# The input's turn to columns moved into the count stage of a graph-network kernel, and the wait for that stage's last stores moved to the first layer's reads

## The chip, the cores and the metric

The kernel runs on one core of a Trainium2 chip. The metric is the device time of one execution in microseconds (us); lower is better. The kernel is compared with the same kernel after one change.

## What is computed

Four graph layers run over 3125 nodes with 128 features and 103125 edges, each followed by a residual and a layer norm. The part that matters here is the first (`L0`), cut to its core:

```
def _gat_forward(x, src, dst, W, a_src, a_dst, b):       # three times, N = 3125 nodes, 128 features
    z = x
    for l in range(3):
        h = z @ W[l]
        e = leaky_relu((h @ a_src[l])[src] + (h @ a_dst[l])[dst], 0.2)
        p = exp(e - segment_max(e, dst)[dst])
        alpha = p / segment_sum(p, dst)[dst]
        z = segment_sum(alpha[:, None] * h[src], dst) + b[l]
        z = relu((z - mean(z)) * rsqrt(var(z) + EPS))
    return z
...
x = layernorm(x + L0(x, edges)); x = layernorm(x + L1(x, edges)); x = layernorm(x + L2(...)); x = layernorm(x + L3(...))
```

## The kernel before

Nodes are laid out as 25 blocks of 125 (`NB`, `P`). Edges are never gathered one by one. A first stage, `count_edges`, turns the edge list into dense tables: for each pair (source node, destination node) the number of edges, once for each of three edge types and once for all types together. They are written to memory in fp16 as `counts` and `counts_all`, one slab of 128 x 3200 entries per table for each of the 25 blocks. Every later layer reads these slabs back and uses them as matmul operands, with a mask on them.

The program is a series of blocks. In a block each engine has its own instruction list; at the end of a block all five engines meet (each runs a DRAIN and a semaphore step, POOL releases them). `nc.cleanup_on_exit()` adds, at its end, a clearing of the semaphores that its body used and one more meeting.

`count_edges` loops over 25 blocks `i`. DVE builds one-hot tiles (L334, L339), TensorE multiplies them into PSUM banks 0 to 4 (L384), ScalarE moves the result into the SBUF tile `stage` (L438; three slots, used in turn). TensorE adds the three edge types up with an identity matmul into banks 5 and 6 (`add_up`, L370) and ScalarE moves that sum into `total` (L427; two slots). The last fifth of block `i`'s sum is taken in the pass of block `i+1`; for the last block it stands behind the loop (`add_up(NB, 0, own=False)` on TensorE and `move_total(NB, 0)` on ScalarE). POOL then adds the self loops on the diagonal (L322, three operations on `stage` and one on `total`), and SP issues four stores, three from `stage` (L453) and one from `total` (L455). Each store adds 16 to the semaphore `stored`, which starts at 64 * STAGES. SP's last instruction of the stage is the line

```
sp.wait_ge(stored, 64 * NB + 64 * STAGES)
```

that is, SP waits until the last store has landed in memory, and the meeting at the block's end waits for SP. DVE and TensorE have two versions of the loop, of which one runs (`If`/`Else` on the value `wide`); the branch over the other version is the line L376 on TensorE.

Behind the meeting and the clearing stands a block of its own, `turn_to_columns` with tag `t0`: 25 fp32 transposes on TensorE (L468) bring the input `x` (rows) into PSUM banks 0 to 6, four blocks to a bank, and DVE (L482, even banks) and ScalarE (L488, odd banks) copy them into `zT`, the input as columns.

Then three times `layer_one` and `batch_norm`. `layer_one` projects `zT` on TensorE, 25 blocks (L714), then 7 matmuls for the attention addends (L974). Before the first table can be used DVE and ScalarE work out maxima, exponentials and the value tiles. SP issues five reads of `counts_all` into `ct` at the block's start (L829), and further ones in the loop. ScalarE makes a mask (L845), DVE multiplies it with `ct` into `sel` (L902) and makes the rest `ct - sel` (L908); TensorE multiplies `sel` with the value tiles (L990 clears a bank, L994). The tiles `ct`, `sel` and `tmp` are allocated in `layer_one`, the result `z` around it. `hx`, `num` and others lie where the count stage's tiles were; so nothing of `layer_one` may run before the stage's stores have read `stage` and `total`.

## Time and profile before

| what | value |
|---|---|
| three runs | 2629.78 us median (2629.09 to 2636.94) |
| the profiled execution, its own time | 2629.96 us |
| span of that execution, first to last instruction | 2628.2 us |
| instructions | 89600 |
| busy share of the span | PE 82%, DVE 80%, ACT 69%, POOL 3% |
| mean granted TensorE clock | 0.914 |
| edges counted (stage `count_edges`), about | 61 to 475 us |
| first layer's TensorE work begins | 481.87 us |

The profile gives all times from the start of the span. "Idle before" behind a row is the time in which the engine stood still before that row, and what ended it. Engine names with a q (SPq, PEldq, POOLq) are an engine's sequencer: DMA issues, branches, drains, semaphore steps. The granted clock is a share of full speed: 1.00 is 2.4 GHz, 0.50 is 1.2 GHz.

### The profile page before, as it was taken

To read this page: it belongs to the slowest core of one execution; us is meant where nothing else is said; L and a number is where in the kernel's file an instruction comes from. 1 tells how busy PE (TensorE), PEld (TensorE's weight loads), DVE (VectorE), ACT (ScalarE), POOL (GpSimd) and SP (SyncE) were. 2 spreads that over 40 slices of the span, in tenths; PEclk is the share of its full clock that TensorE was granted. 3 is DMA by queue.
4 is the path that set the end of the run, shared out by engine and by line. 5 is a ranking of instruction groups with operands and counts; after the bars stand their busy time and mean duration, and the time that the engine had idled before them with its cause. 6 is when DMAs were issued, how large, how long until landed. Compare 5 with 4: busy or idle time off the path is not lost. (4 is left out here: it accounts for less than half of the span.)

```text
span 2628.2 us, 89600 instructions
## 1 busy us (share of the span) xinstructions
PE 2149.9 (82%) x34184; PEld 1898.2 (72%) x34184; DVE 2095.8 (80%) x4406; ACT 1814.1 (69%) x3002; POOL 70.4 (3%) x140
## 2 busy tenths in 40 slices
PE   3999999699699798594968999779996899758736
PEld 3655555599698797593967899679995899748624
DVE  6999999687877877516169999799997999957963
ACT  5899999566665775202048999599986999647522
POOL 2111111000000000000000000000000000000000
PEclk8999999799899899697988999899998999979868
DMA  4345554442342341271812331133312333025200
GB/s 103 150 200 211 218 218 202 151 137 77 102 141 73 126 138 50 77 235 63 250 63 72 99 115 55 64 90 113 98 41 86 98 108 98 16 88 162 62 0 25
DMA packets 178864, 293.99 MB, mean 112 GB/s; under 512 B 6383, under 2 KB 158834, under 8 KB 178590
## 3 DMA queue, kind: packets, MB, share of 16 engines
q1 hardware_dynamic: 177802, 288.86, 33.4%
q8 instruction: 211, 3.46, 0.6%
q0 software_dynamic: 800, 1.26, 0.2%
q14 instruction: 51, 0.42, 0.1%
HBM read 205.62 MB, written 84.47 MB: 110 GB/s over the span
## 5 line engine op out<-in xcount | busy, mean ns | idle before, releaser
L438 ACT ACTIVATE stage<-ps 125x375 f32 x625 | 314.2, 604 | 39.3 <-PE ps L384 34.9
L339 DVE TENSOR_SCALAR col<-iota_col,window_col 125x376 bf16<-125x376 f16 x1250 | 311.0, 325 | 4.3 <-PE ps L384 4.3
L384 PE MATMUL ps<-col,lo 125*125 125x375 bf16 x1250 | 290.8, 345 | 17.7 <-DVE col L339 17.4
L1079 ACT ACTIVATE r1msk<-r1ad,r1thr 125x640 f16 (+1 forms) x360 | 260.1, 814 | 1.1 <-DVE r1sel L1127 1.1
L1079 ACT ACTIVATE r0msk<-r0ad,r0thr 125x640 f16 (+1 forms) x360 | 260.0, 826 | 0.1
L1079 ACT ACTIVATE r2msk<-r2ad,r2thr 125x640 f16 (+1 forms) x360 | 260.0, 813 | 0.0
L1239 PE MATMUL ps<-r1mv,r1sel 125*128 125x66 f16 x5000 | 245.6, 197 | 12.7 <-DVE r1sel L1127 10.4
L1239 PE MATMUL ps<-r0mv,r0sel 125*128 125x66 f16 x5000 | 247.0, 197 | 8.1 <-DVE r0sel L1127 8.1
L1239 PE MATMUL ps<-r2mv,r2sel 125*128 125x66 f16 x5000 | 245.6, 197 | 9.2 <-DVE r2sel L1127 9.2
L1239 PEld LDWEIGHTS ps<-r1mv,r1sel 125*128 125x128 f16 x5000 | 228.8, 101 | 18.5 <-DVE r1sel L1127 10.2
L384 PEld LDWEIGHTS ps<-col,lo 125*125 125x125 bf16 x1250 | 136.9, 139 | 144.8 <-DVE col L339 141.6
L1239 PEld LDWEIGHTS ps<-r0mv,r0sel 125*128 125x128 f16 x5000 | 230.1, 101 | 13.5 <-DVE r0sel L1127 7.7
L1239 PEld LDWEIGHTS ps<-r2mv,r2sel 125*128 125x128 f16 x5000 | 228.7, 100 | 13.9 <-DVE r2sel L1127 7.8
L1243 PE MATMUL ps<-r0mv,r0ct 125*128 125x132 f16 x1250 | 182.9, 230 | 1.4 <-issue 1.4
L1243 PE MATMUL ps<-r2mv,r2ct 125*128 125x132 f16 x1250 | 181.7, 229 | 0.7 <-issue 0.7
L1335 PE MATMUL ps<-parts,ct 125*128 125x128 f16 x2500 | 152.4, 223 | 36.1 <-DVEq L1344 33.3
L1243 PE MATMUL ps<-r1mv,r1ct 125*128 125x132 f16 x1250 | 181.7, 229 | 0.0
L1335 PEld LDWEIGHTS ps<-parts,ct 125*128 125x128 f16 x2500 | 145.2, 100 | 43.3 <-DVEq L1344 33.7
L994 PE MATMUL ps<-g0mv,g0sel 125*128 125x130 f16 x2500 | 148.7, 220 | 1.1 <-DVE g0sel L908 1.1
L994 PE MATMUL ps<-g1mv,g1sel 125*128 125x130 f16 x2500 | 148.5, 220 | 1.1 <-DVE g1sel L908 1.1
L994 PE MATMUL ps<-g2mv,g2sel 125*128 125x130 f16 x2500 | 148.3, 220 | 1.2 <-DVE g2sel L908 1.2
L994 PEld LDWEIGHTS ps<-g0mv,g0sel 125*128 125x128 f16 x2500 | 146.1, 98 | 2.1 <-issue 1.0
(552 smaller groups left out, 4450.6 us busy)
## 6 DMA issues: line engine op xcount, KB each, us to landing
counts<-stage SPq DMA_DIRECT2D x75, 800.0 KB, 4.8
ct<-counts_all SPq DMA_DIRECT2D x75, 800.0 KB, 4.6
counts_all<-total SPq DMA_DIRECT2D x25, 800.0 KB, 7.3
g0ct<-counts_all SPq DMA_DIRECT2D x25, 800.0 KB, 4.6
g1ct<-counts_all SPq DMA_DIRECT2D x25, 800.0 KB, 4.6
g2ct<-counts_all SPq DMA_DIRECT2D x25, 800.0 KB, 4.6
r0ct<-counts SPq DMA_DIRECT2D x25, 800.0 KB, 5.4
r1ct<-counts SPq DMA_DIRECT2D x25, 800.0 KB, 5.9
```

The source lines that it names most:

```text
L339: ins = v.tensor_scalar(col1[:, b % OHS * WIN + w], K.iota_col[:], K.window_col[:, bass.ds(i * (P // DG) + b, 1), w], None, ALU.is_equal)
L384: ins = pe.matmul(K.ps[0:P, s, 0:GW], lo1[:, b, 0:P, w], col1[:, s * WIN + w, 0:GW], start=(w == 0), stop=(w == WIN - 1))
L438: act.activation(dst.rearrange("p a r h d -> p (a r h) d"), K.ps[0:P, b % OHS, 0:GW].rearrange("p (x d) -> p x d", d=DG), ACT.Copy).then_i ...
L994: ins = pe.matmul(K.ps[:, b, a * F:(a + 1) * F], sel[:, s % 5, a, b], Q.mv[:, s, (2 * p + a) * F:(2 * p + a + 1) * F], start=False, stop=F ...
L1079: act.activation(msk[:, s % 5, n], ad[:, bass.ds(g % 2, 1), h] .rearrange("p a (b d) -> p (a b) d", d=PAD), ACT.Sigmoid, bias=Q.thr[:, 1, ...
L1239: pe.matmul(K.ps[:, b, 2 * h * F:2 * (h + 1) * F], sel[:, s % 5, h, b], vs[:, (h * 2 + p) * 2 * F:(h * 2 + p + 1) * 2 * F], start=False, s ...
L1243: ins = pe.matmul(K.ps[:, b, 0:2 * HF].rearrange("p (h a f) -> p h a f", h=H, a=2)[:, :, 1], ct[0:P, s // 5, b, s % 5], vs[:, (4 + p) * HF ...
L1335: ins = pe.matmul(K.ps[:, b, 0:D], ct[0:P, s // 5, b, s % 5], parts[:, s, p], start=(s == 0 and p == 0), stop=(s == NB - 1 and p == 1))
```

## The change

1. The 25 transposes of `x` move from the block `t0` into `count_edges`, behind `add_up(NB, 0, own=False)`; from block 20 on (banks 5 and 6) they wait until ScalarE has moved the last sum out. The copies into `zT` follow the loop on DVE and stand behind `move_total(NB, 0)` on ScalarE. The block `t0` and its meeting are gone.
2. SP no longer waits for the stores at the end of `count_edges`. The semaphore `stored` lives outside (`K.stored`), and SP waits for the same value in the first layer's block, ahead of its five reads.
3. `stage` and `total` stay allocated until the three layers are done. In the first layer `ct`, `sel` and `tmp` are views of `stage`, and `z` is a view of `total`; all other tiles of the layer lie beside them.

```
@@ count_edges
+        stored = K.stored
+        def columns_of(eng, bank):
+
+            eng.wait_ge(turned, min(4 * bank + 4, NB))
+            w = min(4 * P, N - 4 * P * bank)
+            return K.zT[:, 4 * P * bank:4 * P * bank + w], K.ps[:, bank, 0:w]
...
+                for bank in range(0, 7, 2):
+                    v.tensor_copy(*columns_of(v, bank))
...
                 add_up(NB, 0, own=False)
+                for n in range(NB):
+                    if n == 4 * OHS:
+
+                        pe.wait_ge(moved, 5 * NB + 2)
+                    pe.transpose(K.ps[:, n // 4, (n % 4) * P:(n % 4 + 1) * P], K.x[:, n], K.ident[0:P, 0:P]
+                                 ).then_inc(turned, 1)
...
                 move_total(NB, 0)
+                for bank in range(1, 7, 2):
+                    act.activation(*columns_of(act, bank), ACT.Copy)
...
-                sp.wait_ge(stored, 64 * NB + 64 * STAGES)
@@ layer_one
-        ct = sb("ct", [ROWS, 5, 5, 5, PAD], F16)
+        if behind_stores:
+            room = K.stage[:].rearrange("p a r h d -> p (a r h d)")
+            ct = room[:, 0:125 * PAD].rearrange("p (c b s d) -> p c b s d", c=5, b=5, s=5)
+            sel = room[0:P, 125 * PAD:175 * PAD].rearrange("p (s a b d) -> p s a b d", s=5, a=2, b=5)
+            tmp = room[0:P, 175 * PAD:175 * PAD + 10 * F].bitcast(F32).rearrange("p (b f) -> p b f", f=F)
+        else:
+            ct = sb("ct", [ROWS, 5, 5, 5, PAD], F16)
+            sel = sb("sel", [P, 5, 2, 5, PAD], F16)
+            tmp = sb("tmp", [P, 5, F], F32)
...
+                if behind_stores:
+                    sp.wait_ge(K.stored, 64 * NB + 64 * STAGES)
                 for c in range(5):
                     sp.dma_start(ct[:, c], counts[:, 0:5, 5 * c:5 * c + 5]).then_inc(landed[c], 16)
@@ build
+        K.stored = S("stored")
+        c0 = ctx.enter_context(ExitStack())
+        K.stage = c0.enter_context(nc.sbuf_tensor("stage", [ROWS, STAGES, R, NB, PAD], F16))
+        K.total = c0.enter_context(nc.sbuf_tensor("total", [ROWS, 2, NB, PAD], F16))
...
-        turn_to_columns(nc, K, "t0", K.x, K.zT)
...
-            with nc.cleanup_on_exit(), nc.sbuf_tensor(tag + "z", [P, NB, D], F32) as z:
-                layer_one(nc, K, tag, l, K.counts_all, z, degree=(l == 0))
+            with nc.cleanup_on_exit(), ExitStack() as c2:
+                if l == 0:
+                    z = K.total[0:P].rearrange("p a h d -> p (a h d)").bitcast(F32).rearrange("p (b f) -> p b f", f=D)
+                else:
+                    z = c2.enter_context(nc.sbuf_tensor(tag + "z", [P, NB, D], F32))[:]
+                layer_one(nc, K, tag, l, K.counts_all, z, degree=(l == 0), behind_stores=(l == 0))
                 batch_norm(nc, K, tag + "b", K.zT, K.zT, relu=True, rows=z, bias=col("b0", l))
+            c0.close()
```

Two places show how the instructions stand. The first is TensorE at the end of the count stage (the branch is the one over the unused loop; an UNCONDITIONAL_BRANCH pair such as L312 and L465 stands at the end of a block and the start of the next). Before:

```order
L389 UNCONDITIONAL_BRANCH
L370 MATMUL ps<-stage,ident 125x325 x3
L370 MATMUL ps<-stage,ident 125x300 x3
L312 UNCONDITIONAL_BRANCH
L465 UNCONDITIONAL_BRANCH
L468 MATMUL ps<-ident,x 128x125 x25
L464 UNCONDITIONAL_BRANCH
L968 UNCONDITIONAL_BRANCH
L714 MATMUL ps<-wext,zT 125x130 x25
```

and in the changed kernel:

```order
L398 UNCONDITIONAL_BRANCH
L379 MATMUL ps<-stage,ident 125x325 x3
L379 MATMUL ps<-stage,ident 125x300 x3
L428 MATMUL ps<-ident,x 128x125 x25
L319 UNCONDITIONAL_BRANCH
L992 UNCONDITIONAL_BRANCH
L730 MATMUL ps<-wext,zT 125x130 x25
```

The transposes stand directly behind the last sums, and one block boundary lies between them and the projection where two lay.

The second place is SP at the same boundary, with the semaphores that an instruction waits for (`count_stored` is `stored`). Before:

```order
L455 DMA counts_all<-total 128x3200
L448 REGISTER_ALU
L448 COMPARE_AND_BRANCH
L312 UNCONDITIONAL_BRANCH [waits count_stored]
L826 UNCONDITIONAL_BRANCH [waits barrier_Pool_Activation_PE_DVE_SP_release]
L829 DMA g0ct<-counts_all 128x5x640 x5
```

and in the changed kernel, where `ct` has the name of the tile it lies on, `stage`:

```order
L472 DMA counts_all<-total 128x3200
L465 REGISTER_ALU
L465 COMPARE_AND_BRANCH
L319 UNCONDITIONAL_BRANCH
L848 UNCONDITIONAL_BRANCH [waits barrier_Pool_Activation_PE_DVE_SP_release]
L853 DMA stage<-counts_all 128x5x640 [waits stored]
L853 DMA stage<-counts_all 128x5x640 x4
```

The wait has moved from the instruction that ends SP's part of the count stage to the first read of the layer.

## Rows read from the trace of the kernel before

**Rows 1.** Timeline, 452 to 512 us: start, length, engine, line, operation, [idle before].

```profile
460.58 1.79 PE L370 MATMUL ps<-stage,ident 125*125 125x325 f16 x6 [3.50 <-issue]
463.57 1.18 POOL L322 TENSOR_TENSOR stage<-stage,ident 125x125 f16 x3 [15.27 <-ACT total L427]
465.48 2.04 SPq L453 DMA_DIRECT2D counts<-stage  x3
467.76 1.06 SPq L455 DMA_DIRECT2D counts_all<-total  x1
475.82 5.24 PE L468 MATMUL ps<-ident,x 125*128 125x125 f32 x25 [13.44 <-PEq L1621]
...
480.99 0.59 ACT L488 ACTIVATE zT<-ps 128x500 f32<-128x500 f32 x1 [0.98 <-PE ps L468]
481.87 5.78 PE L714 MATMUL ps<-wext,zT 128*125 128x130 f32 x50 [0.81 <-PEq L464]
...
497.35 0.49 DVE L902 TENSOR_TENSOR g0sel<-g0msk,g0ct 125x640 f16<-125x640 f16 x1 [0.89 <-ACT g0msk L845]
...
499.18 0.38 PE L990 MATMUL ps<-zeros 125*128 125x260 bf16 x1 [6.28 <-issue]
```

**Rows 2.** Waits of SP's queue, 440 to 500 us: total, times, longest.

```profile
SPq L312 <- DMA counts_all<-total: 5.7, 1, 5.7
```

**Rows 3.** Sequencer entries of lines L448, L312, L1621: min/median/max ns, start.

```profile
L448 SPq COMPARE_BRANCH  x1: 40/40/40, 468.9 to 468.9; - x1
...
L312 SPq DRAIN  x1: 7/7/7, 474.9 to 474.9; - x1
...
L1621 PEldq EVENT_SEMAPHORE  x1: 51/51/51, 475.7 to 475.7; - x1
```

**Rows 4.** SP's drains at line L1267 (count three), and the reads ahead of them.

```profile
L1267 SPq DRAIN  x3: 124/124/128, 1094.7 to 2342.1; - x3
...
DMA to landing us min/median/max: 4.5/8.1/11.4
```

**Rows 5.** Windows of TensorE: us, busy, granted clock, DMA share, GB/s.

```profile
460.00:463.00 3.00, 1.79 (x6) 0.54 0.03 8
475.50:481.50 6.00, 5.24 (x25) 0.56 0.00 0
481.87:487.87 6.00, 6.00 (x51) 1.00 0.82 262
...
1360.70:1361.43 0.73, 0.00 (x1) 0.95 0.00 0
1361.43:1362.43 1.00, 1.00 (x4) 0.50 0.01 3
```

**Rows 6.** Timeline of TensorE at the second and third layer's start.

```profile
674.77 7.70 PE L714 MATMUL ps<-wext,zT 128*125 128x130 f32 x50 [8.38 <-PEq L1640]
...
693.85 0.38 PE L990 MATMUL ps<-zeros 125*128 125x260 bf16 x1 [6.14 <-issue]
...
863.55 7.18 PE L714 MATMUL ps<-wext,zT 128*125 128x130 f32 x50 [7.01 <-PEq L1640]
...
882.12 0.38 PE L990 MATMUL ps<-zeros 125*128 125x260 bf16 x1 [6.14 <-issue]
```

**Rows 7.** The first of the layer's reads (L829): issue, and time to landing.

```profile
L829 SPq DMA_DIRECT2D g0ct<-counts_all x1: 402/402/402, 481.8 to 481.8; - x1
...
DMA to landing us min/median/max: 6.1/6.1/6.1
```

**Rows 8.** Timeline of POOL, the pass before the last.

```profile
446.20 1.71 POOL L322 TENSOR_TENSOR stage<-stage,ident 125x125 f16 x3 [13.61 <-ACT total L427]
```

**Rows 9.** TensorE's branch over the unused loop (L376), in ns.

```profile
L376 PEldq COMPARE_BRANCH  x1: 3667/3667/3667, 456.7 to 456.7; - x1
```

**Rows 10.** DVE in the first layer: a group, busy us, mean ns, idle before; one fp32 row.

```profile
L902 DVE TENSOR_TENSOR g0sel<-g0msk,g0ct 125x640 f16<-125x640 f16 x125 | 61.4, 491 | 19.5 <-PE ps L994 17.3 <-ACT g0msk L845 1.5 <-issue 0.3
...
491.47 0.82 DVE L776 TENSOR_TENSOR g0val<-g0hx,g0u 125x640 f32<-125x640 f32 x1
```

More of the change, by code:

```diff
@@ L308, in count_edges @@
         lo_wide = lo1[:].rearrange("p s l w -> p (s l w)")[:, 0:SLOTS * PAD].rearrange("p (s l) -> p s l", l=PAD)
-        (hot, counted, taken, summed, stored, diag, wide_hot, wide_used, moved) = (
-            S("count_" + n) for n in ("hot", "counted", "taken", "summed", "stored", "diag",
-                                      "wide_hot", "wide_used", "moved"))
+        (hot, counted, taken, summed, diag, wide_hot, wide_used, moved, turned) = (
+            S("count_" + n) for n in ("hot", "counted", "taken", "summed", "diag",
+                                      "wide_hot", "wide_used", "moved", "turned"))
+        stored = K.stored
[3 more added lines that the diff above has]
+            return K.zT[:, 4 * P * bank:4 * P * bank + w], K.ps[:, bank, 0:w]
         with nc.Block() as block:
@@ L787, in layer_one @@
 @phase
-def layer_one(nc, K, S, tag, k, counts, z, degree=False):
+def layer_one(nc, K, S, tag, k, counts, z, degree=False, behind_stores=False):
     F, AHEAD = D + 2, 3
@@ L805, in layer_one @@
         msk = sb("msk", [P, 5, 5, PAD], F16)
-        sel = sb("sel", [P, 5, 2, 5, PAD], F16)
-        tmp = sb("tmp", [P, 5, F], F32)
         landed = [S(f"{tag}_landed{c}") for c in range(5)]
```

2 lines of the change are left out of this document (removed).

## The prediction

> **What bounds the kernel now.** The change touches one place, the passage from the count stage to the first layer, so I read that stretch and not the shares of the whole. First the timeline from 452 to 512 us [rows 1]. TensorE ends the last sums at 460.58 + 1.79 = 462.37 us and then does nothing until the transposes at 475.82, an idle time of 13.44 us. They take 5.24 us, the last copy into the columns starts at 480.99 and takes 0.59, and the layer's projection starts at 481.87. In the same stretch POOL adds the diagonals from 463.57, and SP issues the last four stores, the last one from 467.76 for 1.06 us, to 468.82. So from 468.82 to 475.82 no engine works. The waits of SP's queue say why [rows 2]: SP stood 5.7 us at the end of the stage for the landing of the last store. The sequencer entries give the exact steps [rows 3]: SP passes the loop's last branch at 468.9, its drain stands at 474.9, the clearing of semaphores is over with the release at 475.7, and TensorE starts at 475.82. From SP's drain to TensorE's first instruction of the next block it is 0.92 us.
>
> Two things are therefore serial that need not be: the landing of the stores (468.9 to 474.9), which only the layer's reads and its writes to `stage` and `total` depend on, and the transposes with their copies and meeting (475.82 to 481.87), which depend on nothing that the stores do.
>
> **The change part by part.** *The wait at the stage's end goes.* SP now reaches its drain right behind the branch at 468.9 (40 ns). One question is whether that drain itself waits for the stores. At another place SP drains behind five reads that nobody has waited for [rows 4]: the drain takes 124 ns while those reads take 4.5 to 11.4 us to land. I take 0.12 us. So SP arrives at 469.07, and with the 0.92 us of above the layer could start at 470.0.
>
> *The transposes and copies move.* The same 25 transposes and 7 copies are issued, no DMA among them. They start at 462.37 and take at most the 5.24 us of now, at the lower clock for most of it [rows 1, 5], so they end by 467.6 at the latest; the last copy ends some 0.5 us behind them as now (480.99 + 0.59 against 475.82 + 5.24), at 468.1. The wait ahead of the 21st transpose is for ScalarE's copy of the last sums, two ACTIVATEs that start with the last sum; it is over long before. So SP, at 469.07, still comes last, by about 0.9 us, and the transposes are hidden by POOL's diagonals and SP's issues. If that cover fails, each us of TensorE beyond 0.9 is paid in full.
>
> *One block and its meeting go.* That lies within the same span. The start of the layer moves from 481.87 to 470.0: **-11.9 us**.
>
> *TensorE's clock.* This gives something back. Before, the layer started at 481.87 directly behind the transposes; during these the granted clock rose (0.56 on the mean of 475.5 to 481.5) and the projection ran at 1.00, which is 2.4 GHz [rows 5]. Now a gap lies between the end of the transposes (467.6 or somewhat earlier) and 470.0, 2.4 us or more. A gap of 2.23 us elsewhere shows what then happens [rows 5]: the clock fell in its last part (0.95) and the next work ran at 0.50, 1.2 GHz. What such a start costs the second and third layers show, which begin behind gaps of 8.38 and 7.01 us [rows 6]: the projection takes 7.70 and 7.18 us where the first layer takes 5.78 [rows 1], and from its start to the first matmul on the counts it is 19.08 and 18.57 us where the first layer takes 499.18 - 481.87 = 17.31. So the price is between 0 (the clock holds) and 1.77 us. The longest it could be is half of the time that the clock stays low: a mean of 0.56 over 6 us of transposes is some 5 us at 0.50, that is 2.5 us. I take the middle of the two layers, **+1.5 us**.
>
> *The reads start behind a wait.* SP's wait now stands ahead of the first read; behind it on SP stand only the layer's other reads. The stores land at about 474.8 as before (SP's drain then came at 474.9 [rows 3]), so the first read is issued there instead of at 481.8, still 7 us earlier than now. It landed 6.1 us after its issue [rows 7], that is at 480.9. DVE's first product needs it, 497.35 - 481.87 = 15.5 us after the layer's start [rows 1], at 485.5 or, with the clock's 1.5, at 487.0. There are 4.6 to 6.1 us to spare: **0**. It becomes a wait only if the first landing takes more than 10.7 us.
>
> *DVE beside POOL.* The copies of DVE now run while POOL does the diagonals, and SP's stores wait for POOL. In the pass before the last, where DVE was busy all the time, POOL's three operations took 1.71 us instead of 1.18 [rows 1, 8]. So the price lies between 0 and 0.53 us, and a gain is excluded, as DVE was idle there. DVE has only two or three short copies in this stretch, and I take 0. The Trainium skill, in "SBUF — State Buffer", section "Who interferes with whom", gives the same value for a reason of its own: a DVE instruction with at most one SBUF input and outside its two-port modes does not contend with GpSimd. By that rule the term is 0, by the row alone up to 0.53.
>
> *Rooms on `stage` and `total`.* Same shapes and operations at other addresses: 0, with a rival below.
>
> **The sum.** -11.9 + 1.5 = -10.4 us. The profiled execution took 2629.96 us, 0.18 above the median of the runs, so 2619.6 for it, and **2619.5** against the median. Behind the first layer everything is ordered by meetings, so the shift reaches the end. About 0.3% of this kernel, 7.9 us, is what a measurement can tell from no change; the faster side begins at 2621.9.
>
> **The rivals.** (A) *The forecast*, 0.62.
>
> (B) *The clock holds through the gap.* Then nothing is given back: -11.9, 2618.0. Against it speaks the 2.23 us gap; for it, that this gap may come out shorter, if the transposes are late. 0.13.
>
> (C) *TensorE comes last.* The transposes stand behind the taken branch at L376, which held TensorE for 3.67 us [rows 9]. If their code has to be fetched as well, up to the same again is added: 462.37 + 3.67 + 5.24 + 0.5 = 471.8 instead of 469.07, 2.7 us later. With the clock held, because the gap is then short, it is -9.2, 2620.7; with it low -7.7, 2622.2. Against it: in the trace the six sums behind that branch ran without a break [rows 1]. The Trainium skill ("Runtime: NRT & Kernel Launch", section "Instruction fetch mechanics") has it that a taken branch out of the fetched window stalls and that straight code behind it is fetched ahead; by that rule the branch is paid once, as now, and C adds nothing. 0.10.
>
> (D) *The change doesn't do what it says:* SP's drain, or another engine's, waits for the stores all the same. Then the layer starts where the transposes start now, at 475.82: -6.05, and with the clock low +1.5, so -4.5, 2625.4, no change by the bound. Against it speaks the drain of 124 ns [rows 4], though it stood behind reads and not stores. 0.08.
>
> (E) *Slower: DVE's products lose their rate on the shared tile.* `ct` and `sel` are now pieces of one tile, and 125 products and 125 rests read and write it. An fp16 product of 640 elements takes 0.49 us, an fp32 operation of the same size 0.82 [rows 10]. If the new addresses cost the faster rate, 250 x 0.33 = 82 us are added, of which DVE's idle time at this line, 19.5 us, takes some: +62, 2682. It decides from (10.4 + 19.5) / 250 = 0.12 us more per operation. Against it: the element type, the shapes and the inner strides are the same, and the offsets are whole rows. 0.04.
>
> (F) *The reads come late* by the tail of their landing times (up to 11.4 us [rows 4]): up to 0.7 us where the clock holds, less where it doesn't; 2620 at most. 0.03.
>
> **How the numbers follow.** A, B, C and F lie between 2618.0 and 2622.2. To A belong the bounds 0 to 2.5 for the clock and 0 to 0.53 for POOL, 2618.0 to 2621.1. The runs scatter 0.7 us below their median, which puts the low end at 2617.2; the high end is 2623.0, beyond C. D and E are left out, 0.12 in all. Faster by over 0.3%: A, B, F and most of C, 0.84. Within 0.3%: D and the rest of C, 0.12. Slower: E, 0.04.
>
> **What the changed profile would show.** Transposes directly behind the sums, at 462.4, ended by 467.6; SP's drain near 469.0 and the layer's first matmul near 470.0; no wait of SP at the stage's end but one of some 4.8 us (470.0 to 474.8) ahead of the first read; a granted clock of 0.50 at the projection's start, a projection of 7 to 8 us and 18.5 to 19 us to the first matmul on the counts; no wait of DVE for a read; products of 0.49 us. A layer that starts at 472 is C, one at 475.8 is D; a projection of 5.8 us is B; products of over 0.6 us are E. I am wrong in kind if TensorE or SP waits for the stores anywhere but ahead of the reads.

## The result, and the profile after the change

The changed kernel took 2620.05 us (median of 20 runs, 2612.53 to 2648.96). The kernel before, run beside it, took 2635.14 us (20 runs, 2626.4 to 2655.93, and one of 8823.19); the one run far outside the rest is left out of the ratio, and without it the median is 2634.19. The ratio is 0.996 (95% interval 0.994 to 0.9979): faster, by an amount between 0.2 and 0.6%. By the two medians the gain is 15.1 us (14.1 without that run), which on the scale of the 2629.78 us that the prediction started from is 2614.7 us (2615.7), below the low end of its range (2617.2). By the ratio it is 2619.3. The changed kernel's own median lies 0.5 us above the forecast of 2619.5; what moved is the kernel before, whose median over more runs is 4.4 us above the one of its first three. The runs of both kernels reach far upwards, and what the two numbers say depends on that; so the profile is read first for the passage that the change touches, and then for everything else.

The profiled execution after the change is one of the long ones: 2648.96 us, with a span of 2647.2 us. The passage between the two stages reads as follows (timeline from 484 to 512 us; start, length, engine, line, operation, idle before; it answers to [rows 1]).

```profile
484.02 1.80 PE L379 MATMUL ps<-stage,ident 125*125 125x325 f16 x6 [3.38 <-issue]
485.62 4.78 PE L428 MATMUL ps<-ident,x 125*128 125x125 f32 x25
487.02 1.18 POOL L329 TENSOR_TENSOR stage<-stage,ident 125x125 f16 x3 [15.15 <-ACT total L442]
488.93 2.05 SPq L470 DMA_DIRECT2D counts<-stage  x3
...
490.33 0.59 ACT L460 ACTIVATE zT<-ps 128x500 f32<-128x500 f32 x1 [0.55 <-PE ps L428]
491.22 1.07 SPq L472 DMA_DIRECT2D counts_all<-total  x1
493.42 7.25 PE L730 MATMUL ps<-wext,zT 128*125 128x130 f32 x50 [3.01 <-PEq L1649]
498.57 4.44 SPq L853 DMA_DIRECT2D stage<-counts_all  x5
...
512.05 0.37 PE L1014 MATMUL ps<-zeros 125*128 125x260 bf16 x1 [6.14 <-issue]
```

The sums (L379) begin 23.44 us later than before (484.02 against 460.58); that is a matter of the count stage and comes below. Counted from the sums, the passage does what the change says. The transposes (L428) stand directly behind the sums and are over 6.38 us after the sums began. POOL's diagonals take 1.18 us beside DVE's copies, as they did alone. SP issues the last store until 492.29, and the layer's projection (L730) begins at 493.42, 9.40 us after the sums, where it was 21.29. The first matmul on the counts (L1014) comes 18.63 us behind that, where it was 17.31. From the sums to it the time is 28.03 us, against 38.60 before: **10.57 us less**.

Three further views belong to it. SP's waits (470 to 530 us; in total, times, longest) show where the stores are now waited for, the sequencer's entries (min/median/max ns, start; as in [rows 3]) when SP drains, and the windows (length, busy time and count of PE, PEld, DVE, ACT and POOL, granted clock, DMA share, GB/s; they answer to [rows 5]) show the clock.

```profile
SPq L853 <- DMA counts_all<-total: 5.2, 1, 5.2
```

```profile
L1649 SPq DRAIN  x1: 7/7/7, 492.7 to 492.7; - x1
```

```profile
485.50:490.50 5.00, 4.90 (x27) 4.64 (x25) 1.95 (x3) 2.12 (x5) 1.56 (x4) 0.59 0.15 63
490.50:493.40 2.90, 0.00 (x0) 0.02 (x1) 0.28 (x2) 0.42 (x1) 0.03 (x1) 0.94 1.02 424
493.40:496.00 2.60, 2.58 (x12) 2.60 (x13) 0.00 (x0) 1.17 (x5) 0.14 (x1) 0.50 1.03 431
496.00:500.00 4.00, 4.00 (x36) 4.00 (x36) 2.55 (x4) 3.80 (x17) 0.00 (x0) 0.94 0.52 166
```

The wait of 5.7 us at the end of the stage [rows 2] is gone, SP drains at 492.7, 0.4 us after the last store's issue ended, and a wait of 5.2 us stands ahead of the first read. In the idle 2.9 us behind the transposes the granted clock fell, and the projection began at 0.50, which is 1.2 GHz.

The layer's products show that neither the shared tile nor the late reads cost anything (groups of the first layer, 485 to 680 us: busy us, mean ns, idle before; [rows 10] shows the same group before, as L902).

```profile
L926 DVE TENSOR_TENSOR stage<-g0msk,stage 125x640 f16<-125x640 f16 x125 | 61.1, 489 | 20.9 <-PE ps L1018 18.6 <-ACT g0msk L869 1.6 <-issue 0.3
L932 DVE TENSOR_TENSOR stage<-stage 125x640 f16<-125x640 f16 x125 | 60.4, 484 | 0.0
```

They take 489 and 484 ns, and no DMA is among the things that DVE waited for.

Where did the 23.44 us go that this execution lost ahead of the sums? The timeline of the count stage shows two passes in which POOL's diagonals took 14.14 and 21.54 us, where [rows 8] has 1.71. The second of them, with DVE's rows of the same time:

```profile
283.46 0.82 DVE L341 TENSOR_TENSOR lo<-iota_pair,window_lo 125x1280 bf16<-125x1280 f16 x1
283.63 21.54 POOL L329 TENSOR_TENSOR stage<-stage,ident 125x125 f16 x3 [13.61 <-ACT total L442]
284.19 2.36 DVE L346 TENSOR_SCALAR col<-iota_col,window_col 125x376 bf16<-125x376 f16 x10
...
302.23 1.91 DVE L346 TENSOR_SCALAR col<-iota_col,window_col 125x376 bf16<-125x376 f16 x8
305.13 0.42 POOL L329 TENSOR_TENSOR total<-total,ident 125x125 f16 x1
```

DVE works without a break from 283.46 to 304.14, and POOL's operation is not done in all that time. It ends when DVE has nothing left to do, because TensorE waits for ScalarE, ScalarE for the stores of the earlier pass, and these for POOL. I call this a hold-up. Most of the other part of the 29 us by which this execution lies above the median lies in later layers and is taken up with the experiments.

### The profile page after: what moved, and what is told of

It is laid out like the page before. It is cut to its first block and busy times, and to the rows that moved or that the text cites. A ratio compares the mean times of both kernels' runs of the same rounds, so it can differ in the third digit from the quotient of the medians.

```text
span 2647.2 us, 89588 instructions
## 1 busy us (share of the span) xinstructions
PE 2157.7 (82%) x34184; PEld 1908.0 (72%) x34184; DVE 2093.8 (79%) x4406; ACT 1815.0 (69%) x3002; POOL 100.2 (4%) x140
## 5 line engine op out<-in xcount | busy, mean ns | idle before, releaser
L393 PE MATMUL ps<-col,lo 125*125 125x375 bf16 x1250 | 288.9, 345 | 15.1 <-DVE col L346 14.8
L1263 PEld LDWEIGHTS ps<-r1mv,r1sel 125*128 125x128 f16 x5000 | 230.3, 101 | 21.8 <-DVE r1sel L1151 10.3
L1267 PE MATMUL ps<-r1mv,r1ct 125*128 125x132 f16 x1250 | 182.4, 230 | 0.0
L1267 PE MATMUL ps<-r2mv,r2ct 125*128 125x132 f16 x1250 | 182.3, 230 | 0.0
L1267 PE MATMUL ps<-r0mv,r0ct 125*128 125x132 f16 x1250 | 182.2, 230 | 0.0
L379 PE MATMUL ps<-stage,ident 125*125 x756 | 130.4, 308 | 33.9 <-ACT total L442 30.4
L1018 PE MATMUL ps<-g0mv,stage 125*128 125x130 f16 x2500 | 150.0, 221 | 1.2 <-DVE stage L932 1.2
```

The costliest lines, as they stand in the source:

```text
L379: ins = pe.matmul(K.ps[0:P, OHS + half, 0:(h1 - h0) * NB], K.ident16[0:P, 0:P], stage[0:P, bass.ds(slot, 1), r, h0:h1, bass.ds(25 * q, 25) ...
L393: ins = pe.matmul(K.ps[0:P, s, 0:GW], lo1[:, b, 0:P, w], col1[:, s * WIN + w, 0:GW], start=(w == 0), stop=(w == WIN - 1))
L1018: ins = pe.matmul(K.ps[:, b, a * F:(a + 1) * F], sel[:, s % 5, a, b], Q.mv[:, s, (2 * p + a) * F:(2 * p + a + 1) * F], start=False, stop=F ...
L1263: pe.matmul(K.ps[:, b, 2 * h * F:2 * (h + 1) * F], sel[:, s % 5, h, b], vs[:, (h * 2 + p) * 2 * F:(h * 2 + p + 1) * 2 * F], start=False, s ...
L1267: ins = pe.matmul(K.ps[:, b, 0:2 * HF].rearrange("p (h a f) -> p h a f", h=H, a=2)[:, :, 1], ct[0:P, s // 5, b, s % 5], vs[:, (4 + p) * HF ...
```

## The experiments

All differences below are between medians, with the kernel before on the same chip; an interval behind a ratio is at 95%. "Passage" is the time from the start of the last sums to the first matmul on the counts in that kernel's profile (38.60 us before, 28.03 after). "Loops" is the sum, over the three layers of the second kind (tags `r0` to `r2`), of the time from the first clearing matmul of the layer to the next layer's start (883.39 before, 888.93 after).

### Which part of the change gives what

The kernel after was run once more without an edit:

> The changed kernel once more, unaltered. In the profile after the change, times counted from the start of the last sums (L379) agree with the sum of the prediction: layer start 9.4 us later instead of 21.3. Yet its runs scatter from 2612 to 2649 us, those of before from 2626 to 2656. Theory S (the scatter comes from single passes of the count stage in which POOL's diagonal waits 14 to 21 us, whatever the change): the least disturbed runs of the two kernels lie 10.4 us apart (2619.3 against 2629.7), and the medians differ by more or less than that by chance, anything between -6 and -15. Rival S2 (the change itself makes such passes rarer, a gain of its own): the median lies 14 us or more below that of the kernel before again.

It took 2617.54 us against 2631.03; ratio 0.9948 (0.993 to 0.9966), -13.5 us. Passage 27.31, loops 883.50, no hold-up.

Then one half of the change alone, the transposes in the count stage, with SP's wait where it was and the tiles of before:

```
 in the count stage:  + 25 transposes behind add_up(NB, 0), + copies on DVE and ScalarE
 on SP:                 sp.wait_ge(stored, 64 * NB + 64 * STAGES)      (kept at the stage's end)
 behind it:           - turn_to_columns(nc, K, "t0", K.x, K.zT)
```

> The kernel before with one part of the change alone: the transposes and copies join the count stage, SP still waits for the stores at the stage's end, rooms as before. By the prediction's steps the layer starts where the transposes started, 15.2 us after the start of the last sums instead of 21.3, -6.05, and its projection then starts at 0.50 of the clock, +1.5: -4.5 in sum among undisturbed runs. If the meeting and the clearing were what costs, it would be below -1.

Measured: 2627.01 us, 0.9985 (0.9975 to 0.9995), -4.0. Passage 33.68, so -4.92. Its timeline:

```profile
458.75 1.01 PE L378 MATMUL ps<-stage,ident 125*125 125x325 f16 x6 [3.22 <-issue]
...
465.16 1.06 SPq L471 DMA_DIRECT2D counts_all<-total  x1
473.19 5.55 SPq L845 DMA_DIRECT2D g0ct<-counts_all  x5
473.23 7.82 PE L730 MATMUL ps<-wext,zT 128*125 128x130 f32 x50 [10.80 <-PEq L1637]
```

From the end of the last store's issue at 466.22 to the layer's start at 473.23 every engine stands still again: the landing alone now sets the layer's start, 14.48 us after the sums, and with a gap of 10.80 us ahead of it the projection takes 7.82 us.

The other half alone, the wait at the layer's reads and the rooms on the stored tiles, with the transposes in a block of their own:

```
 in the count stage:  - sp.wait_ge(stored, ...)
 in the first layer:  + sp.wait_ge(K.stored, 64 * NB + 64 * STAGES) ahead of the reads, rooms on stage and total
 between them:          turn_to_columns(nc, K, "t0", K.x, K.zT)        (kept)
```

> The other part alone: the wait for the stores stands ahead of the layer's reads and the rooms lie on the stored tiles, but the turn to columns is a block of its own behind the count stage. By the prediction's steps the transposes start at 9.4 us behind the start of the last sums instead of 15.2, the layer follows directly behind them with the clock at 1.00, and nothing is given back: -5.9 among undisturbed runs. With the other part alone that makes -10.4, the whole. If the reads behind the wait were late, DVE's first product would wait for a read.

Measured: 2624.11 us, 0.9969 (0.9957 to 0.9981), -6.9. Passage 32.04, -6.56:

```profile
459.73 1.80 PE L371 MATMUL ps<-stage,ident 125*125 125x325 f16 x6 [3.29 <-issue]
...
466.92 1.05 SPq L456 DMA_DIRECT2D counts_all<-total  x1
469.08 4.34 PE L468 MATMUL ps<-ident,x 125*128 125x125 f32 x25 [7.55 <-PEq L1633]
474.19 5.33 SPq L837 DMA_DIRECT2D stage<-counts_all  x5
474.23 5.78 PE L714 MATMUL ps<-wext,zT 128*125 128x130 f32 x50 [0.81 <-PEq L464]
```

Here the transposes keep TensorE at work until just ahead of the projection, and it takes 5.78 us, as before [rows 1]. The two halves give -4.92 and -6.56 in the passage, -11.48 together, and the whole change -10.57. So each half pays by itself, and the whole is nearly their sum. The difference of 0.91 us comes from the clock. The layer starts 6.81 us earlier with the first half and 6.79 with the second, 13.60 together against 11.89 for the whole; of these 1.71 us, 0.79 are sums that ran in 1.01 us instead of 1.80 in e2's profile, and 0.90 are transposes that ran in 4.34 us instead of 5.24 in e3's. On the other side, from the layer's start to the first matmul on the counts it is 19.20 us with the first half, 17.54 with the second and 18.63 with the whole, where it was 17.31: the halves pay 2.12 us there and the whole 1.32.

### What the clock costs

The kernel after with 16 more transposes, into a bank that nothing uses, behind the 25. They fill the gap ahead of the projection and change no result:

```
+                for n in range(16):
+                    pe.transpose(K.ps[:, 7, 0:P], K.x[:, n], K.ident[0:P, 0:P])
```

> The changed kernel with 16 more transposes on TensorE, of x into a bank that nobody reads, behind the 25 and ahead of the stage's end; they fill the 3 us in which TensorE waits for SP. If the clock term is right, the projection then runs at 1.00 (5.8 us instead of 7.2) and from its start to the first matmul on the counts it is 17.3 us instead of 18.6: 1.3 us faster than the changed kernel, -11.7 against the kernel before. If the clock is not the cause, no difference.

```profile
459.91 1.80 PE L379 MATMUL ps<-stage,ident 125*125 125x325 f16 x6 [3.32 <-issue]
461.51 4.83 PE L428 MATMUL ps<-ident,x 125*128 125x125 f32 x25
...
466.18 1.87 PE L431 MATMUL ps<-ident,x 125*128 125x125 f32 x16
...
469.29 5.78 PE L732 MATMUL ps<-wext,zT 128*125 128x130 f32 x50 [1.24 <-PEq L1651]
...
486.45 0.38 PE L1016 MATMUL ps<-zeros 125*128 125x260 bf16 x1 [6.14 <-issue]
```

The layer starts 9.38 us after the sums, as in the kernel after, and the gap is now 1.24 us; the projection takes 5.78 us and the first matmul on the counts comes after 17.16. The passage is 26.54, 1.49 us less than after: the clock's term of the prediction, by itself. And yet the whole kernel took 2624.53 us, 0.9974 (0.9966 to 0.9983), only -6.5, when -12 stood in the passage. Its loops take 891.64 us. The 5.5 us between the two led to the next question.

### Where TensorE's code lies

The 16 transposes are 32 instructions of TensorE (each loads weights), and they move all its later code. Theory C: the place of the code sets stalls in the long loops. Rival P: the loss was chance, or the clock. First, 32 steps on a semaphore that nothing waits for, at the start of TensorE's list, in both kernels (they run from 0.8 to 5.6 us, long before its first work at 23 us, so they cost nothing themselves); then 224 of them with the 16 transposes, which makes 256 instructions; and the kernel after a third time.

```
+                for n in range(32):          (224 in the third)
+                    pe.sem_inc(filler, 1)
```

> The kernel before with 32 semaphore steps on TensorE ahead of its first work, where it stands idle until 23.7 us; they cost no time there and move all later code of TensorE by 32 instructions. That is as much as the 16 extra transposes of the warm kernel (a weight load and a matmul each) moved it. Theory C (where a loop's code lies decides how long TensorE stands for code in the later layers): some 7 us slower than the kernel before, as the warm kernel was some 7 us slower than the changed kernel in spite of a passage that was 1.4 us shorter. Rival P (the warm kernel differs by the clock's state and by chance): no difference, within 2 us.

> The changed kernel with the same 32 steps. Theory C: its passage stays as it is and its code lies as in the warm kernel, so -5 to -6 us against the kernel before instead of -13. Rival P: -10 to -14, as the changed kernel.

> The warm kernel (16 extra transposes) with 224 such steps, so that the code behind the passage lies 256 instructions further than in the changed kernel. The Trainium skill (Runtime: NRT & Kernel Launch, section Instruction fetch mechanics) has code refilled in blocks of 256 instructions; by that rule the code then lies in its blocks as in the changed kernel. Theory C: the loss of the warm kernel is gone and the clock's 1.4 us remain, -12 to -15 against the kernel before, the fastest of all. Rival P: as the warm kernel, -6 to -7.

> The changed kernel unaltered once more, beside the three others. Both theories: between -10 and -14 against the kernel before. The seam alone, read from the traces between the start of the last sums and the first matmul on the counts, is -10.6 to -11.3; what the median shows beyond that is the scatter of the later layers.

The kernel before with 32 steps: 2635.86 us, 1.0021 (1.0009 to 1.0033), **+6.0**, passage 39.31, loops 891.62. The kernel after with 32: 2625.62, 0.9985 (0.9974 to 0.9995), -4.2, passage 28.21, loops 889.29. The kernel after alone: 2621.06, 0.9956 (0.994 to 0.9971), -8.8. So 32 instructions that do nothing cost 6.0 us in the kernel before, and 4.6 in the kernel after. With 224 steps and the transposes: 2630.55, 0.9997 (0.9983 to 1.0011), +0.7, far from the -12 that Theory C wanted. But its profile says why (TensorE's first rows, and the sequencer's steps, min/median/max ns, first and last start):

```profile
35.34 10.90 PE L271 MATMUL ps<-above,ones 125*125 125x315 f16 x66 [35.34 <-issue]
```

```profile
L266 PEldq EVENT_SEMAPHORE  x224: 51/51/51, 0.8 to 35.1; - x112
```

The steps took until 35.1 us, and TensorE's first work came at 35.34 instead of 23.14 in the kernel after (e1): 12.2 us were the price of the edit. Without it the kernel stands at -11.5, and its loops take 883.85 us. This was an experiment with a cost that I had not seen ahead, so it was done again with steps that are never executed: they stand in the branch for the wide counting, which is jumped over.

```
                 with pe.Else():
                     pe.sem_inc(wide_used, 1)
+                    for n in range(32):      (224, 256, 32, 128)
+                        pe.sem_inc(wide_used, 1)
```

> The kernel after, with the 16 further transposes (32 instructions of TensorE) and 224 semaphore steps of TensorE that are never executed: they stand in the branch for the wide counting, which is jumped over, ahead of all the layers' code. The layers' code of TensorE so lies 256 instructions further than in the kernel after. Theory C (the place of the code, in blocks of 256 instructions, sets stalls in the long loops of the second kind of layer): the loops are as in the kernel after, the clock's 1.5 us are gained, and nothing is paid at the start: 11 to 13 us below the kernel before, some 6 us below what the 16 transposes alone gave (2624.5 against 2631.0). Theory P (the 32 steps and the 16 transposes cost what they cost by chance of the clock): as the 16 transposes alone, 5 to 7 us below the kernel before.

> The kernel after with 256 semaphore steps of TensorE that are never executed, in the branch that is jumped over. Theory C, blocks of 256: the same place within a block, so as the kernel after, 9 to 13 us below the kernel before. If only the distance counts and not the place in a block, some other number, most likely 3 to 7 us below. Theory P: 9 to 13 us below.

> The kernel after with 32 such steps, never executed. Theory C: as with the 32 executed steps, 4 to 6 us below the kernel before, with the three loops of the second kind of layer together 5 us longer than in the kernel after (some 889 us against 883.5). Theory P, or if it was the execution of the steps that cost: as the kernel after, 9 to 13 us below.

> The kernel after with 128 such steps, never executed: half a block. Theory C: another place in the block; the loops' sum differs from 883.5 us by up to some 8 us to either side, so 2 to 16 us below the kernel before. Theory P: 9 to 13 us below.

The kernel before stood at 2634.41 us on this chip. With 256: 2623.57, 0.9968 (0.9941 to 0.9995), -10.8. With 32: 2631.28, 0.9995 (0.9973 to 1.0018), -3.1. With 128: 2631.24, 0.9993 (0.9969 to 1.0018), -3.2. The intervals of the three overlap, since the runs scatter by 22 to 33 us here, but the loops in the profiles don't: 883.69, 889.75 and 895.09 us. In the kernel with 224 and the transposes they take 886.69. Sorted by place, over all profiles of this study:

| TensorE's later code moved by | profiles | loops, us | mean | idle that ended in "issue" in the loops, us |
|---|---|---|---|---|
| 0, or 256 (within 4 instructions) | 15 | 880.2 to 888.9 | 885.2 | 0.7 to 13.4 (mean 7.7) |
| 32 | 4 | 889.3 to 891.6 | 890.6 | 7.9 to 12.2 (mean 10.3) |
| 128 | 1 | 895.1 | | 13.8 |

(The last column adds the idle times over 0.3 us in TensorE's timeline there, without the one of 5.61 at each loop's first clearing.) On the mean the loops are longer by 5.4 us. Idle time for which the profile shows no reason grows with it, but only by 2.6 us on the mean, and its ranges overlap: the kernel after in its fourth execution (h2) has 13.4 us of it in loops of 884.53 us. So the stalls are a part of the 5.4 us at most; where the rest lies was not found. In the kernel before with 32 steps two such rows are:

```profile
1614.63 0.40 PE L1238 MATMUL ps<-zeros 125*128 125x264 bf16 x1 [3.43 <-issue]
...
1824.32 0.22 PE L1242 MATMUL ps<-r1mv,r1sel 125*128 125x66 f16 x1 [1.88 <-issue]
```

That the place costs time is shown on the mean of the profiles: all four with a shift of 32 lie above all fifteen without, though the nearest two are 0.4 us apart, and the four with a shift of 256 have a mean of 885.4 us against 885.1 of the eleven with none. The steps that are never executed (889.75 us with 32 of them) speak against their execution as the cause. That the stalls are fetches of code is an inference. The Trainium skill, "Runtime: NRT & Kernel Launch", section "Instruction fetch mechanics", gives TensorE's instruction memory 2048 instructions, refilled in blocks of 256, and has a taken branch out of it wait for the target's block. By that rule a shift by 256 costs nothing and one by 32 may; the measured loops agree (885.4 and 890.6 us, against 885.1 without a shift). One pass of this loop has 1250 matmuls with a weight load each, 2500 instructions.

The first of the four, with the 16 transposes to hold the clock up as well, should have been the best version. It took 2628.11, 0.9967 (0.9944 to 0.9989), -6.3, in runs from 2610.58 to 2636.17: a median where Theory P had it (-5 to -7) and not Theory C (-11 to -13), with a scatter that leaves both open. In its profile the clock was not held either. The gap ahead of the projection is 2.36 us, the granted clock was still 1.00 in it, and it fell to 0.50 some 1 us into the projection:

```profile
469.48 7.44 PE L734 MATMUL ps<-wext,zT 128*125 128x130 f32 x50 [2.36 <-PEq L1653]
```

```profile
467.00:469.45 2.45, 0.12 (x2) 0.00 (x1) 0.00 (x0) 0.00 (x0) 0.01 (x1) 1.00 1.01 418
470.50:473.50 3.00, 3.00 (x16) 3.00 (x15) 0.82 (x1) 2.02 (x8) 0.00 (x0) 0.50 1.04 429
```

Its passage is 28.21 us, as in the kernel after. So the 16 transposes held the clock in e4, in f3 and in the repetition below, each with 17.16 us to the first matmul on the counts, but not in this execution (18.83). The kernel was measured once more (h1).

### What makes the scatter

The runs of the kernel after scatter by 36 us in the first comparison, around a passage that stays within 2.2 us in its four profiles (27.31 to 29.52). Theory S: POOL's hold-ups do it. Theory T: the later layers. In two kernels POOL's addition was replaced by a step on its semaphore, which leaves the self loops out of the counts:

```
-                        pool.tensor_tensor(own, own, K.ident16[0:P, 0:P].unsqueeze(1), ALU.add).then_inc(diag, 1)
+                        pool.sem_inc(diag, 1)
```

> The kernel with the 16 further transposes and 224 steps that are never executed, once more. Theory C: the transposes keep the clock up (1.5 us) and the layers' code lies as in the kernel after: 11 to 13 us below the kernel before and 1 to 2 us below the kernel after on the same chip. If the 16 transposes cost something that the place of the code does not explain: 5 to 8 us below the kernel before.

> The kernel after, unaltered, on the same chip as the others: 10 to 11 us below the kernel before by the passage alone; 8.8 to 13.5 us below by the comparisons so far.

> The kernel after with POOL's addition of the diagonals left out (one step on the semaphore in its place), so the self loops are missing from the counts. Theory S (POOL's operation, held up by DVE in some pass, makes the long runs of either kernel): runs over 2625 us vanish, the spread from the lowest to the highest is under 10 us, and the lower half is 1 to 2 us below that of the kernel after, since POOL's 1.2 us lie on the way of SP at the passage. Theory T (the scatter comes from the layers behind): the spread stays as that of the kernel after beside it, 14 to 30 us, and the median is 1 to 2 us below it.

> The kernel before with POOL's addition of the diagonals left out, so the self loops are missing. Theory S: no run over 2635 us, the spread under 8 us, the median 1 to 2 us below the lower half of the kernel before. Theory T: the same spread as the kernel before beside it (14 to 25 us), the median 1 to 2 us below its median. The difference to the kernel after without the diagonals stays 9.5 to 11 us in either case.

The kernel before scattered more on this chip than on any other: 2638.13 us (2626.62 to 2659.47). The kernel after: 2631.99 (2617.19 to 2644.96 in 11 runs; one more of 2658.14 us is left out, as in the ratio), 0.9962 (0.9932 to 0.9992), -6.1. The one with the transposes and 224 skipped steps: 2626.76 (2612.67 to 2644.98), 0.9962 (0.9929 to 0.9994), -11.4. So the kernel meant as the best has the same ratio as the kernel after; its 1.5 us are in the profile (a passage of 26.54 us against 28.03) and were not to be seen in the runs.

Without the diagonals: after 2594.92 us (2588.12 to 2596.47), 0.9828 (0.9784 to 0.9872); before 2607.72 us (2604.24 to 2611.21), 0.9882 (0.9838 to 0.9926). The spread falls to 8.4 and 7.0 us (6 runs each), beside 28 and 33 with the diagonals (11 and 23 runs). That is what Theory S asked, and more: the medians fell by 37 and 30 us, not by 1 to 2. Leaving the additions out takes away the hold-ups and everything else that POOL does to DVE, so this pair alone does not tell them apart. Hold-ups are a part of the fall; for the rest the windows of 200 to 250 us, where neither kernel has one, tell it (columns as above; first the kernel after, e1, then the one without diagonals):

```profile
200.00:250.00 50.00, 48.40 (x257) 29.12 (x256) 50.00 (x177) 47.66 (x113) 6.30 (x12) 1.00 0.53 221
```

```profile
200.00:250.00 50.00, 49.98 (x269) 30.49 (x268) 50.00 (x185) 49.36 (x117) 0.00 (x0) 1.00 0.54 224
```

With POOL at rest DVE does 185 operations where it did 177, and TensorE is busy all the time instead of 48.40 us. So POOL's work holds DVE up by some 4% in ordinary passes too. One such pass in e1 shows how: beside POOL's four operations DVE does five operations in 2.10 us, just behind them eight.

```profile
209.50:211.60 2.10, 1.74 (x11) 1.06 (x9) 2.10 (x5) 2.04 (x6) 2.10 (x4) 1.00 0.00 0
211.80:213.90 2.10, 2.10 (x13) 1.47 (x14) 2.10 (x8) 2.10 (x5) 0.00 (x0) 1.00 0.57 241
```

Over some 400 us of counting 4% is, as an estimate from these counts, 16 us of the 20 by which the last sums start earlier, at 439.76 us (e1: 459.60):

```profile
439.76 1.80 PE L379 MATMUL ps<-stage,ident 125*125 125x325 f16 x6 [3.34 <-issue]
441.36 3.68 PE L428 MATMUL ps<-ident,x 125*128 125x125 f32 x25
447.47 5.78 PE L730 MATMUL ps<-wext,zT 128*125 128x130 f32 x50 [2.43 <-PEq L1649]
```

Here the layer starts 7.71 us after the sums, the gap is 2.43 us, and the clock held: rival B of the prediction, in a kernel where POOL's 1.2 us are off SP's way. The difference of the two kernels is 12.8 us, not the 9.5 to 11 expected; the passage, 24.87 against 36.10, has 11.2 of them.

Both kernels with the diagonals in place that were profiled on this chip (h1, h2) had one hold-up. In the kernel after, with the ordinary pass ahead of it:

```profile
208.46 0.84 DVE L341 TENSOR_TENSOR lo<-iota_pair,window_lo 125x1280 bf16<-125x1280 f16 x1
208.68 1.69 POOL L329 TENSOR_TENSOR stage<-stage,ident 125x125 f16 x3 [13.61 <-ACT total L442]
...
224.16 0.85 DVE L341 TENSOR_TENSOR lo<-iota_pair,window_lo 125x1280 bf16<-125x1280 f16 x1
224.37 21.54 POOL L329 TENSOR_TENSOR stage<-stage,ident 125x125 f16 x3 [13.61 <-ACT total L442]
224.90 2.39 DVE L346 TENSOR_SCALAR col<-iota_col,window_col 125x376 bf16<-125x376 f16 x10
...
242.92 1.96 DVE L346 TENSOR_SCALAR col<-iota_col,window_col 125x376 bf16<-125x376 f16 x8
245.88 0.42 POOL L329 TENSOR_TENSOR total<-total,ident 125x125 f16 x1
```

The two passes begin alike, POOL 0.2 us behind the start of DVE's L341. In one POOL gets through, in the other it waits for 20 us, until DVE's last operation ends at 244.88. The last sums then start at 472.78 us, 13.2 us later than in e1. The profiled executions of the kernel after show the price: 2617.49 us with no hold-up (e1), 2632.96 with this one, 2648.96 with two (484.02, 24.4 us late). A fourth (f4) took 2625.02 us without any, so 7.5 us between two executions have other causes. No profile of the kernel before caught a hold-up; that its long runs have them too is inferred from the runs without diagonals and with the wait below.

To keep the diagonals and take the hold-up away, DVE was made to wait, at group 20 of each pass, until POOL is done with the pass before (the semaphore starts at 4, so that the first wait is on a positive value, and SP's own wait on it is raised by the same 4):

```
                             v.wait_ge(counted, i * (P // DG) + b + 1)
+                            if b == 20:
+                                v.wait_ge(diag, 4 * i + 4)
```

> The kernel after with one wait more: DVE, at the group 20 of each pass of the count stage, waits until POOL has added the diagonals of the pass before. Theory S (POOL's operation is held up until DVE runs out of work, 12 to 13 us for each such pass, and this makes the long runs of both kernels): a held-up pass now costs 2 us at most, no pass shows a POOL operation of over 5 us, the runs over 2629 us vanish, the median is 2617 to 2622 us and the spread under 12 us, whatever the kernel before does beside it. Theory T (the scatter comes from the layers behind): spread and median as those of the kernel after.

> The kernel before with the same wait. Theory S: the median 2627 to 2632 us, the spread under 12 us, and the difference to the kernel after with the wait 9.5 to 11.5 us, what the passage between the stages gave in the profiles. Theory T: as the kernel before beside it.

After with this wait: 2621.4 us (2615.61 to 2630.63), 0.9961 (0.9945 to 0.9976); before with it: 2632.07 us (2626.62 to 2634.82), 1.0005 (0.9991 to 1.002); the kernel before beside them 2630.61 (2620.41 to 2641.25). What DVE waited for in the count stage of the first (in total, times, longest), and POOL's group (busy us, mean ns, idle before):

```profile
DVE lo L344 <- POOL total L330: 3.3, 1, 3.3
DVE col L349 <- PE ps L396: 1.1, 2, 0.8
```

```profile
L330 POOL TENSOR_TENSOR stage<-stage,ident 125x125 f16 x72 | 40.0, 582 | 343.7 <-ACT total L445 309.5 <-issue 34.2
```

In this execution DVE waited in one pass, for 3.3 us, more than the 2 us expected; the last sums start at 460.13 us, 0.5 us later than in e1, where a hold-up made them 12 to 13 us late. No POOL operation is over 5 us in either profile (the longest, 3.71 for three, is in the kernel before with the wait), and the medians of 2621.4 and 2632.07 us lie at the upper ends of what Theory S named (2622 and 2632). The spreads are 15.0 and 8.2 us against 20.8 beside them; one run of 2630.63 us lies above the 2629 named, and the 15.0 above the 12, so a part of the scatter comes from elsewhere. The difference of the two kernels is **10.7 us**, while the passages in their two profiles differ by 8.75 (29.44 against 38.19), so the agreement with the -10.57 above is in part luck. The wait does not make a kernel faster where hold-ups are few: the kernel before has 2632.07 us with it and 2630.61 without, the kernel after 2621.4 with it and 2617.54 and 2621.06 without on two other chips.

## Why the prediction came out as it did

| step | predicted, us | measured, counted from the sums |
|---|---|---|
| SP at its drain | 469.07, that is 8.49 | 8.68 |
| the transposes end | at latest 7.02 | 6.38 |
| the layer starts | 9.42 | 9.40; 8.59 to 9.40 in the other runs of this kernel |
| start of the layer, difference | -11.9 | -11.89 |
| from there to the first matmul on the counts | 18.5 to 19 | 18.63; 18.72, 19.95 and 20.12 in others |
| first read issued, behind the layer's start | 4.8 | 5.15 |
| DVE waits for a read | no | no |
| POOL's three operations beside the copies | 1.18 to 1.71 | 1.18 |
| product on the shared tile | 0.49 | 0.489 |
| the passage | -10.4 | -10.57 |

*The wait, the drain and the transposes.* The drain does not wait for the stores (rival D is out: SP drained 0.4 us after the last store's issue ended, and its wait for the stores was over only 5.15 us into the layer). TensorE does not come last (rival C is out: the transposes followed the sums at once in all profiles). e2 and e3 show the two serial things that the prediction named one by one: each half takes its own out and leaves the idle time of the other, 10.80 us ahead of the projection in e2 and 7.55 us ahead of the transposes in e3. That the start moved by 11.89 us where 11.9 were forecast is in part luck: in other executions of the same kernel it moved by up to 12.70, as the sums ran at the higher clock (1.01 us instead of 1.80 in e1).

*The clock.* The term of +1.5 measured +1.3 here, and e4 gave 1.49 back by filling the gap. Two other profiles of the kernel have 19.95 and 20.12 instead of 18.63, a price of up to 2.8 us, a little over the longest that I had worked out (2.5). Rival B did not occur in this kernel, with gaps of 3.0 to 4.9 us; it did with a gap of 2.43 us in the kernel without diagonals, but not with one of 2.36 us in g1. So the length of the gap alone does not tell which of the two happens. By the passage, the kernel after gains 9.1 to 11.3 us in its four profiles (29.52, 28.65, 28.03 and 27.31 us against 38.60).

*Reads, POOL, tiles.* Terms of zero, and zero is what they measured. Rivals E and F are out.

*The step that failed* is the one that made the range: "The runs scatter 0.7 us below their median, which puts the low end at 2617.2". Three runs of the kernel before stood behind that 0.7 and behind the 2629.78 us that everything was counted from; the highest of the three, 7.2 us above the median, was not used. Over 19 runs the median was 2634.19, and so the difference of the medians came out at 14.1 us (15.1 with the run of 8823.19), not at 10.4, while the passage gave 10.57. I treated everything outside the passage as the same in both kernels. It is the same in kind but not in each execution: in the profiles the count stage loses 12 to 13 us to each hold-up of POOL, and the three loops take 883.5 to 888.9 us in four executions of the same kernel. The prediction, though it read POOL's operation of 1.71 us beside DVE [rows 8] and priced the same contention at 0 to 0.53 us for the passage, did not ask what it does in the 24 passes ahead of it. So medians of a few runs can hold different numbers of hold-ups: the unaltered change gave -14.1, -13.5, -8.8 and -6.1 us in four comparisons of medians, and -10.7 between the two kernels with the guarding wait. Which of this made the kernel before slower in its 17 further runs is not shown, as none of them was profiled. Beside this a trifle: counted from 2629.78 the forecast's -10.4 gives 2619.4, and the times of the rivals, too, lie 0.1 to 0.2 us too high.

The Trainium skill, "SBUF — State Buffer", section "Who interferes with whom", has DVE and GpSimd share one pair of ports under an exclusive lock, in which the loser blocks for the whole instruction of the other; L341 has two SBUF inputs, so by that rule the two contend. The trace agrees that POOL blocks, but for 75 instructions of DVE on end, 20 us, and not for the 0.8 us of one. That the ports are what POOL waits for is an inference; the runs show only that it gets done when DVE runs dry.

*What stays open.* Why POOL gets through in most passes and not in some, from what looks like the same start, was not found. Some runs of the kernel after lie at 2610 to 2614 us, 5 us or more below its usual 2619; none of them was profiled. What decides the rest of the scatter that the guarding wait left (15.0 us) is not known either. And that a hold-up made a long run is shown for the profiled ones alone, all of them with the change in place.

## What to carry to other kernels

A wait for stores at a stage's end can move to the first instruction that needs them, and independent work behind the stage can move into it; here each paid by itself, 6.56 and 4.92 us of the passage, and the two together gave 10.57. A change worth 10 us is not read from medians when the kernel has events of 12 us that come or not: first find in the profile what is rare and long, here one POOL operation of 20 us, and compare kernels from which it is taken away. And an edit of a few instructions can cost more by where it puts the code behind it than it gains (here some 5 us against 1.5); a control with as many instructions that are never executed tells the two apart.

## What was unexpected about the hardware

- One POOL operation on 125 x 125 fp16 elements took 20 us beside a DVE that never paused, and ended when DVE ran dry; DVE's rows of the same time kept their usual length (0.82 to 0.85 us for L341). Leaving POOL's operations out let DVE do 4% more in the same time even where no hold-up was.
- 32 instructions more ahead of TensorE's later code made three later loops longer by 5.4 us in all on the mean of four profiles (4.6 in the one where they are never executed), and 256 made no difference (885.4 us against 885.1).
- A step on a semaphore by TensorE's sequencer took 154 ns (224 steps from 0.8 to 35.1 us), though each shows a duration of 51 ns.
- The granted clock fell in a gap of 3.01 us between two stretches of matmuls (after) and held through one of 2.43 us (h3) and one of 1.24 us (e4), and the work behind the gap started at 0.50 in the first case alone. Behind a gap of 2.36 us (g1) the work started at 1.00 and fell to 0.50 some 1 us later; and ahead of the last sums the clock held at 1.00 through a gap of 3.64 us in e1, where in the kernel before it fell in one of 3.50 us.
